# Scores from three bf16 parts in six row groups, logits from one fp32 copy, and new orders on every engine

## The chip, the cores and the metric

The kernel runs on the eight cores of one Trainium2 chip. Each core takes four of the 32 sequences ("batches" b = 0 to 3 below) and does all of the work on them; nothing is sent between cores. The time is that of the slowest core in device microseconds (us), the median of three runs. The engines of a core are TensorE (PE; its weight loads are listed as PEld), VectorE (DVE), ScalarE (ACT), GpSimd (POOL) and SyncE (SP, which here only issues DMAs). Each works through its own list of instructions in the order in which the kernel writes them, and semaphores order the engines against each other.

## What is computed

For x of 32 x 256 x 128 in fp32, cut to its steps:

```python
q, k, v = phi(x @ W_q), phi(x @ W_k), x @ W_v            # phi = elu + 1, 64 wide
u  = x + causal_linear_attention(q, k, v) @ W_o
xh = layernorm(u)                                        # no weights
r  = rotary(xh)                                          # 16 heads of 8
q, k, v = r @ Wq + bq, r @ Wk + bk, xh @ Wv + bv
attn = softmax(causal(q k^T / sqrt(8)))                  # per head, 256 x 256
x1 = layernorm(xh + (attn v) @ Wo + bo) * w1 + b1
gates = softmax(x1 @ gate_w + gate_b); the top two of 8 experts
y  = layernorm(x1 + sum over the two of gate * (x1 @ expert_w + expert_b)) * w2 + b2
out = layernorm(xh + y)
```

## The kernel before

**Stages.** The linear attention is done for two batches at a time (pair j): `lin_projections`, `feature_map`, `key_sums` (a scan along the tokens), `lin_scores`, `lin_mask`, `lin_values`, `lin_output` and `lin_residual`. Then each batch goes through `statistics0`, `moments0`, `root0`, `norm0` (which gives xh), `rotary` (which gives q_in), `inputs` (PE transposes of xh and q_in), `queries_keys`, and then the softmax attention, the output projection, the first norm with its affine, the gate, the experts and two more norms.

**Scores.** A head has only 8 features, so the scores of a head would use 8 of PE's 128 rows. The kernel uses more rows for precision: `high_parts` (ACT) rounds queries and keys to fp32r, `low_parts` (DVE) keeps what was rounded away, and `stack_rows` (SP) copies the parts by DMA into rows of `qk_st` so that one matmul sums three products: high by high, high by low and low by high. Each copy moves 256 KB; there are three for a batch. The unused rows hold zeros for queries and -1 for keys, and two of them (126 and 127) later receive the row maxima of the queries in two parts, so that a second pass gives the scores less their maximum.

**Units.** For a batch the scores are made twice, in 12 units each (4 groups of 4 heads by 3). `a_unit` (query by key, with the mask added by a bf16 matmul of `above_b`) feeds `maxima` on DVE; after half of the units `maxima_turned` (PE) turns the maxima, `maxima_high` (ACT) and `maxima_low` (DVE) split them, and `maxima_rows` (SP) copies them into `qk_st`. `b_unit` (key by query) feeds `exps` on ACT, `causal` on POOL zeroes the upper half, and `weighted` (PE) multiplies by the values. The first unit of a group in `a_unit` and the third in `b_unit` have four matmuls of 128 columns; each of the others has two of 256.

**Gate.** `x1_turned` transposes x1 on PE, `x1_high` (ACT) and `x1_low` (DVE) split it into two fp32r parts, `logits` takes both, and DVE goes on with `top_two`, `places`, `places_float`, `hits`, `gate_sum` and `gates`. `experts` has four units of two experts for a batch (ep 0 to 3), three fp32r products each. `combine` (DVE) adds the experts of ep 0 and 2, `gate_experts` (ACT) and `gated_sum` (POOL) those of 1 and 3, and `total` (DVE) joins the two; in the last batch `combine` does all four.

**What sets the order.** The calls on each engine stand in a fixed list. PE's list mixes `a_unit` of batch b + 1 with `b_unit` of batch b, so that DVE's maxima and ACT's exponentials run side by side. Score banks in PSUM: three for `a_unit` (two in the last batch), two for `b_unit`.

## Time and profile before

| what | value |
| --- | --- |
| time, median of 3 runs | 141.27 us (141.21 to 141.55) |
| the profiled execution's own time | 141.38 us |
| its span, first to last instruction on the slowest core | 139.8 us |
| spans of the eight cores | 137.2 to 139.8 us |
| busy: PE, DVE, ACT, POOL | 110.5, 98.7, 71.0, 69.2 us |

The profile follows the slowest core. PE's granted clock on this core is 2.4 GHz while PE works, but for a stretch between 21 and 25 us at 1.2 GHz, behind some 2 us in which PE had nothing to do; the mean clock of the span is 0.954 to 0.955 of full on three cores and 0.966 to 0.976 on the other five. A busy share is an average over stages: in the first third the engines take turns along one chain, in the middle PE always has a matmul running, and in the last quarter they take turns again. Where the text speaks of a start-to-start time, that is the distance between the starts of two instructions of a kind, which for PE is shorter than the duration of one, since matmuls overlap.

### The profile page before, as it was taken

The numbers are of one execution on the slowest core, as the hardware profiler recorded it, in microseconds if no ns is written. First come the engines' busy times: TensorE is split into PE (matmuls) and PEld (weight loads), VectorE is DVE, ScalarE is ACT, GpSimd is POOL, SyncE is SP. The second block draws the span as 40 slices with busy tenths as digits, with TensorE's granted clock in tenths as the row PEclk, the third lists the DMA queues.
The fourth block names the chain that finished last, engine by engine and source line by source line (L and its number), as shares of the span: only waits on it lengthen the run. The fifth ranks groups of instructions, "written<-read, shape, count | busy, mean of one in ns | idle before, by whom it ended". The sixth has DMA issues, their size and how long they took to land.

```text
span 139.8 us, 3445 instructions; the slowest of 8 cores (137.2 to 139.8 us)
## 1 busy us (share of the span) xinstructions
PE 110.5 (79%) x943; PEld 90.3 (65%) x953; DVE 98.7 (71%) x317; ACT 71.0 (51%) x181; POOL 69.2 (49%) x79
## 2 busy tenths in 40 slices
PE   0197948966989999999999999999987895987000
PEld 0064627644868887798787968989767794667000
DVE  3924687454999568558985696884876686887981
ACT  4043514342115876967575636567769757436050
POOL 7999100601995688333261964363858934233000
PEclk9999995999999999999999999999999999999655
DMA  1997100053500033000510000000000010000102
GB/s 38 272 270 250 46 0 7 8 142 93 178 34 4 9 92 142 2 7 13 165 57 0 12 0 0 5 7 2 2 5 0 0 42 5 0 0 0 40 0 77
DMA packets 5940, 7.08 MB, mean 51 GB/s; under 512 B 417, under 2 KB 4769, under 8 KB 5922
## 3 DMA queue, kind: packets, MB, share of 16 engines
q1 hardware_dynamic: 5778, 6.77, 16.0%
q10 hardware_dynamic: 144, 0.10, 0.5%
q8 instruction: 8, 0.13, 0.4%
q14 instruction: 10, 0.08, 0.2%
HBM read 3.07 MB, written 0.52 MB: 26 GB/s over the span
## 4 chain that ended last, share of the span: by engine, by line
PE 50%; DVE 22%; issue 12%; DMA 8%; ACT 4%; DVEq 1%; POOL 1%; SPq 0%; ACTq 0%; POOLq 0%
PE bank L634 5%; PE bank L591 5%; PE bank L655 5%; PE bank L596 5%; DMA qk_st<-hl 4%; PE bank L639 4%; DMA pack<-params 4%; DVE mx L1363 3%; PE bank L477 3%; PE bank L724 3%; DVE x_in L1474 2%; PE bank L558 2%; DVE st L1280 2%; PE bank L599 2%; PE bank L696 2%
## 5 line engine op out<-in xcount | busy, mean ns | idle before, releaser
L1363 DVE TENSOR_REDUCE mx<-bank 128x2 f32<-128x512 f32 (+1 forms) x48 | 30.5, 680 | 4.9 <-PE bank L591 2.6
L1008 ACT ACTIVATE shared<-bank 128x512 f32<-128x512 f32 x48 | 27.1, 596 | 13.4 <-PE bank L639 5.8
L1778 POOL TENSOR_SCALAR_AFFINE_SELECT shared<-shared 128x1024 f32<-128x1024 f32 x16 | 17.4, 1092 | 16.5 <-ACT shared L1008 16.5
L724 PE MATMUL bank<-w_hl,x_hl 128*128 128x256 f32 x96 | 15.6, 280 | 0.0
L596 PE MATMUL bank<-qk_st 126*128 126x256 f32 x64 | 13.8, 310 | 0.3 <-DVE mx L1363 0.3
L634 PE MATMUL bank<-qk_st 128*128 128x256 f32 x64 | 13.6, 312 | 0.0
L724 PEld LDWEIGHTS bank<-w_hl,x_hl 128*128 128x128 f32 x96 | 13.6, 188 | 0.0
L1065 ACT ACTIVATE ve<-mv,eps_tile 128x2 f32<-128x2 f32 x16 | 4.7, 295 | 14.6 <-DVE mv L1286 14.6
L591 PE MATMUL bank<-qk_st 126*128 126x128 f32 x64 | 12.0, 309 | 0.0
L655 PE MATMUL bank<-shared,v_aug 128*32 128x256 f32 x128 | 10.6, 390 | 0.7 <-POOL shared L1778 0.7
L1760 POOL MEMSET qk_st<- 128x4096 f32 x3 | 10.5, 3512 | 0.4 <-POOLq L1966 0.4
L1789 POOL TENSOR_TENSOR rot_c<-xh,pack 128x256 f32<-128x256 f32 x3 | 1.9, 634 | 17.3 <-DVE xh L1297 17.3
L596 PEld LDWEIGHTS bank<-qk_st 126*128 126x128 f32 x64 | 9.8, 191 | 1.0 <-issue 0.9
L722 PE MATMUL bank<-eb_st,ones_r 128*128 128x256 f32 x32 | 9.8, 307 | 0.7 <-DVE x_in L1474 0.7
L634 PEld LDWEIGHTS bank<-qk_st 128*128 128x128 f32 x64 | 9.3, 190 | 1.3 <-issue 1.2
L639 PE MATMUL bank<-qk_st 128*128 128x128 f32 x64 | 10.1, 280 | 0.0
L591 PEld LDWEIGHTS bank<-qk_st 126*128 126x128 f32 x64 | 9.7, 192 | 0.5
L1474 DVE SCALAR_TENSOR_TENSOR x_in<-bank,gate,x_in 128x128 f32<-128x128 f32 x32 | 8.9, 343 | 1.6 <-PE bank L724 1.5
L477 PE MATMUL bank<-shared,pack 128*64 128x256 f32 x16 | 3.9, 639 | 6.5 <-DMA pack<-params 6.5
L599 PE MATMUL bank<-above_b,ident_b 128*128 128x256 bf16 x32 | 9.1, 284 | 0.0
L639 PEld LDWEIGHTS bank<-qk_st 128*128 128x128 f32 x64 | 8.6, 192 | 0.2
L1349 DVE SCALAR_TENSOR_TENSOR hl<-bank,pack,hl 128x256 fp32r<-128x256 f32 x8 | 3.5, 480 | 5.4 <-ACT hl L975 5.4
(144 smaller groups left out, 254.1 us busy)
## 6 DMA issues: line engine op xcount, KB each, us to landing
qk_st<-hl SPq DMA_DIRECT2D x12, 256.0 KB
pack<-params SPq DMA_DIRECT2D x1, 780.0 KB, 11.8
pack<-params SPq DMA_DIRECT2D x1, 705.0 KB, 10.9
shared<-xt SPq DMA_DIRECT2D x2, 256.0 KB, 5.1
x_in<-x SPq DMA_DIRECT2D x2, 256.0 KB, 7.7
out<-u_lin SPq DMA_DIRECT2D x4, 128.0 KB, 1.9
pack<-params SPq DMA_DIRECT2D x1, 385.0 KB, 7.2
qk_st<-m_hl SPq DMA_DIRECT2D x16, 8.0 KB
```

Of the source, the lines that this page charges most:

```text
L591: last = mm(bank_[:, g * P:(g + 1) * P], q_st[i][0:ROW_MAX, h, 0:P], k_st[i][0:ROW_MAX, h, 0:P], start=False, stop=g == G - 1)
L596: mm(bank_[:, (g % 2) * T:(g % 2 + 1) * T], q_st[i][0:ROW_MAX, h, P:T], k_st[i][0:ROW_MAX, h, :], start=g % 2 == 0, stop=False)
L599: last = mm(own, ident_b[:, :], above_b[:, 0:2 * P].rearrange("p (g x) -> p g x", g=2), start=False, stop=True)
L634: last = mm(bank_[:, (g % 2) * T:(g % 2 + 1) * T], k_st[i][:, h, 0:P], q_st[i][:, h, :], start=True, stop=True)
L639: last = mm(bank_[:, g * P:(g + 1) * P], k_st[i][:, h, P:T], q_st[i][:, h, P:T], start=True, stop=True)
L655: mm(PV[rows, col:col + T], v_aug[b % 3][:, 0, h, :], probs[c % 2][:, 0:3:2, g, :], start=True, stop=False)
L724: last = mm(dst, x1_hl[b % 2][:, part, t * P:(t + 1) * P], w_hl[:, w_part, cols], start=False, stop=(part, w_part) == (0, 1))
L1008: run(dst, src, ACT.Exp, scale=SCALE).then_inc(b_used.sem, 1)
L1363: vec.tensor_reduce(dst, query_bank(b, slot)[:, :].rearrange("p (g x) -> p g x", g=heads), AX.X, ALU.max).then_inc(a_used.sem, 1)
L1474: vec.scalar_tensor_tensor(acc[:, t, k % 2, :], expert_bank(b, ep)[:, t * EW + i * D:t * EW + (i + 1) * D], gate[:, t, 2 * ep + i:2 * ep + ...
L1760: gp.memset(k_st[i][:, :, :].bitcast(F32), -1.0).then_inc(k_st_set.sem, 1)
L1778: gp.affine_select(out=blocks, in_=blocks, compare_op=ALU.is_ge, fill=0.0, base=0, pattern=[[0, 2 * G], [1, P]], channel_multiplier=-1).th ...
```

## The change

Queries and keys are split into three bf16 parts (high, middle, low) instead of two fp32r ones, and six products are kept instead of three (high-high, high-middle, middle-high, middle-middle, high-low, low-high). `qk_st` becomes bf16, half as large; rows 125 to 127 take the maxima in three bf16 parts. Each batch then has six DMA copies of 128 KB instead of three of 256 KB, and three small copies per half for the maxima instead of two. The rest after the high part is written by DVE in fp32 (`rest_parts`, two instructions as before), ACT makes the middle part (`middle_parts`, new), and DVE the low part (`low_parts`, now one instruction over 512 elements). The maxima are split on DVE before they are turned (`maxima_parts`, `maxima_rest`, `maxima_low`: four instructions on 16 elements for a half), PE turns 24 columns of bf16 at once, and ACT copies them (`maxima_copy`). The memsets of `qk_st` write half the bytes: -1.0058441162109375 is the fp32 word that reads as two bf16 -1.

`logits` takes one fp32 copy of x1 (`x1_copy` on ACT) instead of two parts, and the fp32r parts for the experts are made on POOL (`x1_parts`). `hits` compares the places without the cast to float. In the last batch ep 1 goes by ACT and POOL (`gate_experts`, `gated_sum`), `total` joins it, and the gate is made from exp * 1/sum (`last_shares`) and then the selection (`last_gates`). The loads at the start are in another order, with the weights of the gate and experts (section 3, 780 KB) behind the first batch's stack copies. The lists of all five engines are written anew. The core of the diff:

```diff
+HIGH, MIDDLE, LOW = range(3)
+PAIRS = ((HIGH, HIGH, 0), (HIGH, MIDDLE, 64), (MIDDLE, HIGH, 1), (MIDDLE, MIDDLE, 65), (HIGH, LOW, 2), (LOW, HIGH, 66))
...
+ROW_MAX = 125
+ROW_END = ROW_MAX + 3
+NSTACK = len(PAIRS)
+MINUS_ONES = -1.0058441162109375
...
+        parts = ring("parts", 2, [P, 6, T], BF16)
+        rest = sb("rest", [P, 2, T])
+        qk_st = ring("qk_st", 3, [P, H, 2, T], BF16)
...
-                sp.dma_start(rows[0], hl[k][:, 0:3:2, :].bitcast(F32)).then_inc(stack_landed[b].sem, 16)
-                sp.wait_ge(lo_ready.sem, lo_ready.at(b))
-                for dst, parts in ((rows[1], slice(0, 4, 3)), (rows[2], slice(1, 3))):
-                    sp.dma_start(dst, hl[k][:, parts, :].bitcast(F32)).then_inc(stack_landed[b].sem, 16)
+                for n, (qp, kp, row) in enumerate(PAIRS):
+                    if n == 1:
+                        sp.wait_ge(mid_ready.sem, mid_ready.at(b))
+                    elif n == 4:
+                        sp.wait_ge(lo_ready.sem, lo_ready.at(b))
+                    dst = qk_st[i][row:row + ROW_STEP * (HD - 1) + 1:ROW_STEP, :, :, :].rearrange("d h n t -> d (h n t)")
+                    sp.dma_start(dst, parts[k][:, qp:kp + 4:kp + 3 - qp, :]).then_inc(stack_landed[b].sem, 16)
...
             def maxima_rows(b, hf):
-                sp.wait_ge(mlo_ready.sem, mlo_ready.at(b, hf + 1))
-                for r in range(2):
-                    sp.dma_start(q_st[b % 3][ROW_MAX + r:ROW_MAX + r + 1, hf * HH:(hf + 1) * HH, :].bitcast(F32),
-                                 m_hl[hf][:, r, :].bitcast(F32)).then_inc(m_landed[hf].sem, 16)
+                sp.wait_ge(mT_copied.sem, mT_copied.at(b, hf + 1))
+                for r in range(3):
+                    sp.dma_start(q_st[b % 3][ROW_MAX + r:ROW_MAX + r + 1, hf * HH:(hf + 1) * HH, :],
+                                 m_rows[hf][r * HH:(r + 1) * HH, :]).then_inc(m_landed[hf].sem, 16)
...
             def maxima_turned(b, hf):
-                pe.wait_ge(a_used.sem, a_used.at(b, HALF * (hf + 1)))
+                pe.wait_ge(m_low_ready.sem, m_low_ready.at(b, hf + 1))
                 if hf == 1:
-                    pe.wait_ge(mlo_ready.sem, mlo_ready.at(b, 1))
+                    pe.wait_ge(mT_copied.sem, mT_copied.at(b, 1))
                 elif b + 1 < NB:
                     pe.wait_ge(v_stored.sem, v_stored.at(b + 1))
                 else:
-                    pe.wait_ge(mlo_ready.sem, mlo_ready.at(b - 1))
-                for t in range(NT):
-                    last = nc.tensor.transpose(MA[0:HH, t * P:(t + 1) * P], mx[b % 2][:, t, hf * HH:(hf + 1) * HH],
-                                               ident)
+                    pe.wait_ge(mT_copied.sem, mT_copied.at(b - 1))
+                for t in range(NT):
+                    last = mm(MA[0:3 * HH, t * P:(t + 1) * P], m_parts[hf][:, t, :, :].rearrange("p r h -> p (r h)"),
+                              ident_b[:, :], start=True, stop=True)
                 last.then_inc(mT_ready.sem, 1)
...
             def logits(b):
-                pe.wait_ge(x1_lo_ready.sem, x1_lo_ready.at(b))
-                for t in range(NT):
-                    for part in range(2):
-                        last = mm(chain_bank(b)[:, t * E:(t + 1) * E],
-                                  x1_hl[b % 2][:, part, t * P:(t + 1) * P].bitcast(F32), cut["w_gate"],
-                                  start=part == 0, stop=part == 1)
+                pe.wait_ge(x1T_ready.sem, x1T_ready.at(b))
+                for t in range(NT):
+                    last = mm(chain_bank(b)[:, t * E:(t + 1) * E], x1T[b % 2][:, t * P:(t + 1) * P], cut["w_gate"],
+                              start=True, stop=True)
                 last.then_inc(gl_ready.sem, 1)
...
+                if ep == 0:
+                    pe.wait_ge(x1_lo_ready.sem, x1_lo_ready.at(b))
...
+            def middle_parts(b):
+                act.wait_ge(rest_ready.sem, rest_ready.at(b))
+                run(parts[b % 2][:, MIDDLE:MIDDLE + 4:3, :], rest[:, :, :], ACT.Copy).then_inc(mid_ready.sem, 1)
...
+            def rest_parts(b):
+
+                if b >= 1:
+                    dve.wait_ge(lo_ready.sem, lo_ready.at(b - 1))
+                dve.wait_ge(hi_ready.sem, hi_ready.at(b))
+                for n in range(2):
+                    last = vec.scalar_tensor_tensor(rest[:, n, :], MA[:, n * T:(n + 1) * T], cut["b_qk"][:, n:n + 1],
+                                                    parts[b % 2][:, 3 * n + HIGH, :], ALU.add, ALU.subtract)
+                last.then_inc(rest_ready.sem, 1)
+
             def low_parts(b):
-
-                dve.wait_ge(hi_ready.sem, hi_ready.at(b))
-                if b >= 2:
-
-                    dve.wait_ge(stack_landed[b - 2].sem, stack_landed[b - 2].at(0))
-                for n in range(2):
-                    last = vec.scalar_tensor_tensor(
-                        hl[b % 2][:, 2 * n + 1, :], MA[:, n * T:(n + 1) * T], cut["b_qk"][:, n:n + 1],
-                        hl[b % 2][:, 2 * n, :].bitcast(F32), ALU.add, ALU.subtract)
-                last.then_inc(lo_ready.sem, 1)
+                dve.wait_ge(mid_ready.sem, mid_ready.at(b))
+                vec.tensor_tensor(parts[b % 2][:, LOW:LOW + 4:3, :], rest[:, :, :],
+                                  parts[b % 2][:, MIDDLE:MIDDLE + 4:3, :], ALU.subtract).then_inc(lo_ready.sem, 1)
...
+            def maxima_parts(b, hf):
+
+                m, part = mx[b % 2][:, :, hf * HH:(hf + 1) * HH], m_parts[hf]
+                dve.wait_ge(a_used.sem, a_used.at(b, HALF * (hf + 1)))
+                if b > 0:
+                    dve.wait_ge(mT_ready.sem, mT_ready.at(b - 1, hf + 1))
+                vec.tensor_copy(part[:, :, HIGH, :], m).then_inc(m_high_ready.sem, 1)
+
+            def maxima_rest(b, hf):
+                m, part = mx[b % 2][:, :, hf * HH:(hf + 1) * HH], m_parts[hf]
+                dve.wait_ge(m_high_ready.sem, m_high_ready.at(b, hf + 1))
+                vec.tensor_tensor(m_rest[:, :, :], m, part[:, :, HIGH, :], ALU.subtract).then_inc(m_rest_ready.sem, 1)
+                dve.wait_ge(m_rest_ready.sem, m_rest_ready.at(b, hf + 1))
+                vec.tensor_copy(part[:, :, MIDDLE, :], m_rest[:, :, :]).then_inc(m_middle_ready.sem, 1)
+
             def maxima_low(b, hf):
-                dve.wait_ge(mhi_ready.sem, mhi_ready.at(b, hf + 1))
-                if b > 0:
-                    dve.wait_ge(m_landed[hf].sem, m_landed[hf].at(b - 1))
-                vec.tensor_tensor(m_hl[hf][:, 1, :], MA[0:HH, 0:T], m_hl[hf][:, 0, :].bitcast(F32),
-                                  ALU.subtract).then_inc(mlo_ready.sem, 1)
+                part = m_parts[hf]
+                dve.wait_ge(m_middle_ready.sem, m_middle_ready.at(b, hf + 1))
+                vec.tensor_tensor(part[:, :, LOW, :], m_rest[:, :, :], part[:, :, MIDDLE, :],
+                                  ALU.subtract).then_inc(m_low_ready.sem, 1)
...
             def combine(b, ep):
-                first = ep * (2 if b == LAST else 1)
+                first = (0, None, 2, 4)[ep] if b == LAST else ep
...
+            def last_shares():
+                dve.wait_ge(ge_ready.sem, ge_ready.at(LAST))
+                dve.wait_ge(ginv_ready.sem, ginv_ready.at(LAST))
+                dve.wait_ge(gate_ready.sem, gate_ready.at(LAST - 1))
...
+                                  ALU.mult).then_inc(gsel_ready.sem, 1)
+
+            def last_gates():
+                dve.wait_ge(gsel_ready.sem, gsel_ready.at(LAST))
                 dve.wait_ge(sel_ready.sem, sel_ready.at(LAST))
-                dve.wait_ge(ge_ready.sem, ge_ready.at(LAST))
-                dve.wait_ge(gate_ready.sem, gate_ready.at(LAST - 1))
-                vec.tensor_tensor(gsel[:, :, :], ge[:, :, :], sel[:, :, :], ALU.mult).then_inc(gsel_ready.sem, 1)
+                dve.wait_ge(gated_ready.sem, gated_ready.at(LAST - 1))
+                vec.tensor_tensor(gate[:, :, :], gsel[:, :, :], sel[:, :, :], ALU.mult).then_inc(gate_ready.sem, 1)
...
+            def x1_parts(b):
+                pool.wait_ge(x1T_ready.sem, x1T_ready.at(b))
+                if b >= 2:
+                    pool.wait_ge(ex_ready.sem, ex_ready.at(b - 2))
+                gp.tensor_copy(x1_hl[b % 2][:, 0, :], x1T[b % 2][:, :]).then_inc(x1_hi_ready.sem, 1)
+                pool.wait_ge(x1_hi_ready.sem, x1_hi_ready.at(b))
+                gp.tensor_tensor(x1_hl[b % 2][:, 1, :], x1T[b % 2][:, :], x1_hl[b % 2][:, 0, :].bitcast(F32),
+                                 ALU.subtract).then_inc(x1_lo_ready.sem, 1)
```

**The orders.** On DVE, from the feature map of the first pair on, the scans (SCALAR_TENSOR_TENSOR from `ones_r`) and the products behind them stand before:

```order
L1265 TENSOR_TENSOR shared<-bank,pack 128x384 x2
L1257 SCALAR_TENSOR_TENSOR shared<-ones_r,shared 128x256
L1270 TENSOR_TENSOR shared<-shared 128x256
L1250 SCALAR_TENSOR_TENSOR shared<-shared 128x256 x2
L1274 TENSOR_SCALAR den<-bank 128x4
L1276 RECIPROCAL den_inv<-den 128x4
L1308 SCALAR_TENSOR_TENSOR u_lin<-bank,den_inv,x_in 128x128 x2
L1280 BN_STATS st_0<-u_lin 128x6 x2
L1286 BN_AGGR mv_0<-st_0 128x2 x2
L1257 SCALAR_TENSOR_TENSOR shared<-ones_r,shared 128x256
L1270 TENSOR_TENSOR shared<-shared 128x256
```

and now:

```order
L1281 SCALAR_TENSOR_TENSOR shared<-ones_r,shared 128x256
L1289 TENSOR_TENSOR shared<-bank,pack 128x384 x2
L1294 TENSOR_TENSOR shared<-shared 128x256
L1274 SCALAR_TENSOR_TENSOR shared<-shared 128x256 x2
L1281 SCALAR_TENSOR_TENSOR shared<-ones_r,shared 128x256
L1298 TENSOR_SCALAR den<-bank 128x4
L1300 RECIPROCAL den_inv<-den 128x4
L1294 TENSOR_TENSOR shared<-shared 128x256
L1332 SCALAR_TENSOR_TENSOR u_lin<-bank,den_inv,x_in 128x128 x2
L1304 BN_STATS st_0<-u_lin 128x6 x2
L1310 BN_AGGR mv_0<-st_0 128x2 x2
L1332 SCALAR_TENSOR_TENSOR u_lin<-bank,den_inv,x_in 128x128 x2
```

The scan of pair 0 moved ahead of the masks, and scan and product of pair 1 moved ahead of the first residual (u_lin); behind it the residual of batch 1 now stands ahead of the first norm.

On DVE, from the third unit of batch 0's maxima (mx) on, before:

```order
L1363 TENSOR_REDUCE mx<-bank 128x4
L1363 TENSOR_REDUCE mx<-bank 128x2 x2
L1363 TENSOR_REDUCE mx<-bank 128x4
L1363 TENSOR_REDUCE mx<-bank 128x2
L1370 TENSOR_TENSOR m_hl<-bank,m_hl 8x256
L1363 TENSOR_REDUCE mx<-bank 128x2
L1363 TENSOR_REDUCE mx<-bank 128x4
L1363 TENSOR_REDUCE mx<-bank 128x2 x2
L1363 TENSOR_REDUCE mx<-bank 128x4
```

and now, from the first unit on:

```order
L1388 TENSOR_REDUCE mx<-bank 128x4
L1388 TENSOR_REDUCE mx<-bank 128x2 x2
L1388 TENSOR_REDUCE mx<-bank 128x4
L1388 TENSOR_REDUCE mx<-bank 128x2 x2
L1397 CAST m_parts<-mx 128x2x8
L1310 BN_AGGR mv_3<-st_3 128x2 x2
L1402 TENSOR_TENSOR m_rest<-mx,m_parts 128x16
L1404 CAST m_parts<-m_rest 128x2x8
L1409 TENSOR_TENSOR m_parts<-m_rest,m_parts 128x2x8
L1388 TENSOR_REDUCE mx<-bank 128x4
L1388 TENSOR_REDUCE mx<-bank 128x2 x2
L1388 TENSOR_REDUCE mx<-bank 128x4
```

The split of the maxima (m_parts, m_rest) stands right behind the sixth unit, with one aggregate of batch 3 between, where before one instruction (m_hl) came after the eighth.

On SP's queue, from the second load of parameters on, before:

```order
L383 DMA pack<-params 128x1410
L383 DMA pack<-params 128x1560
L410 DMA qk_st<-hl 8x32x256
L413 DMA qk_st<-hl 8x32x256
L413 DMA qk_st<-hl 8x16x512
L410 DMA qk_st<-hl 8x32x256
L413 DMA qk_st<-hl 8x32x256
L413 DMA qk_st<-hl 8x16x512
L419 DMA qk_st<-m_hl 1x8x256 x4
L393 DMA shared<-expert_b 1x1024
```

and now:

```order
L396 DMA pack<-params 128x1410
L396 DMA pack<-params 128x770
L402 DMA x_in<-x 128x4x128
L426 DMA qk_st<-parts 8x32x256 x5
L426 DMA qk_st<-parts 8x16x512
L396 DMA pack<-params 128x1560
L406 DMA shared<-expert_b 1x1024
L426 DMA qk_st<-parts 8x32x256 x5
L426 DMA qk_st<-parts 8x16x512
L432 DMA qk_st<-m_rows 1x8x256 x6
```

The 1560-wide section and `expert_b` moved between the stack copies of batches 0 and 1, and each batch has six copies.

## Rows read from the trace of the kernel before

**Rows 1.** Stages: stretch, length, busy PE, PEld, DVE, ACT, POOL; clock, DMA, GB/s

```profile
34.00:44.00 10.00, 9.31 (x68) 7.86 (x69) 9.25 (x21) 1.30 (x4) 9.22 (x6) 1.00 0.26 79
44.00:60.00 16.00, 15.92 (x162) 13.46 (x163) 10.95 (x20) 12.95 (x27) 9.34 (x12) 1.00 0.18 54
60.00:80.00 20.00, 20.00 (x194) 17.27 (x197) 14.57 (x34) 13.14 (x28) 8.92 (x10) 1.00 0.14 43
80.00:99.80 19.80, 19.34 (x203) 16.51 (x202) 14.80 (x54) 11.41 (x31) 10.49 (x13) 1.00 0.02 4
```

**Rows 2.** DVE's waits, 44 to 99.8 us: total, times, longest

```profile
DVE m_hl L1370 <- ACT m_hl L992: 2.6, 4, 1.3
DVE mx L1363 <- PE bank L599: 2.1, 3, 1.1
DVE mx L1363 <- PE bank L591: 2.0, 3, 1.4
DVE rd L1377 <- PE bank L669: 1.8, 3, 1.1
DVE lg L1415 <- PE bank L696: 1.4, 1, 1.4
```

**Rows 3.** Chain that ended last: start, its share, line, matmuls; three stretches

```profile
65.50 0.24 PE bank L634 x2
66.10 0.40 PE bank L639 x4
...
72.61 0.22 PE bank L588
...
78.15 0.84 PE bank L696 x8
```

**Rows 4.** Groups by line, 44 to 99.8 us: count; busy us, mean ns; idle before

```profile
L596 PE MATMUL bank<-qk_st 126*128 126x256 f32 x44 | 9.3, 308 | 0.0
L639 PE MATMUL bank<-qk_st 128*128 128x128 f32 x56 | 8.9, 281 | 0.0
```

**Rows 5.** Weight loads of the whole span: busy us, mean ns, idle before

```profile
L591 PEld LDWEIGHTS bank<-qk_st 126*128 126x128 f32 x64 | 9.7, 192 | 0.5
L599 PEld LDWEIGHTS bank<-above_b,ident_b 128*128 128x128 bf16 x32 | 3.1, 97 | 1.4
```

**Rows 6.** Timeline of the start: start, length; idle before in brackets

```profile
12.54 1.02 DVE L1265 TENSOR_TENSOR shared<-bank,pack 128x384 f32<-128x384 f32 x2 [2.19 <-PE bank L494]
14.61 0.75 DVE L1250 SCALAR_TENSOR_TENSOR shared<-shared 128x256 f32<-128x256 f32 x2
27.27 1.52 SPq L413 DMA_DIRECT2D qk_st<-hl  x2
33.83 0.38 PE L588 MATMUL bank<-above_b,ident_b 128*128 128x512 bf16 x1 [1.11 <-DMA qk_st<-hl]
34.71 4.88 DVE L1363 TENSOR_REDUCE mx<-bank 128x4 f32<-128x512 f32 x8 [0.64 <-PE bank L591]
43.84 0.69 PE L634 MATMUL bank<-qk_st 128*128 128x256 f32 x4
```

**Rows 7.** Groups by line, the durations used: busy us, mean ns

```profile
L965 ACT ACTIVATE xqT<-bank 128x512 f32<-128x512 f32 x4 | 2.4, 600 | 5.0 <-PE bank L552 5.0
L1257 DVE TENSOR_TENSOR_SCAN shared<-ones_r,shared 128x256 f32<-128x256 f32 x2 | 1.3, 670 | 0.0
L1370 DVE TENSOR_TENSOR m_hl<-bank,m_hl 8x256 fp32r<-8x256 f32 x8 | 3.2, 405 | 2.6 <-ACT m_hl L992 2.6
L1450 DVE RECIPROCAL ginv<-gsum 128x2 f32<-128x2 f32 x4 | 0.7, 166 | 0.4
```

**Rows 8.** Timeline of the last batch's gate and experts

```profile
123.62 1.03 PE L696 MATMUL bank<-pack,x_hl 128*128 128x8 f32 x8 [0.48 <-DVE x_hl L1407]
124.83 0.17 DVE L1415 TENSOR_TENSOR lg<-bank,pack 128x16 f32<-128x16 f32 x1
128.78 3.70 DVE L1474 SCALAR_TENSOR_TENSOR x_in<-bank,gate,x_in 128x128 f32<-128x128 f32 x14
```

482 lines of the change are left out of this document (248 added, 234 removed).

## The prediction

> **What bounds the kernel now.** I read the busy times by stage first. The reader is to see that PE is the limit only in the middle: between 44 and 99.8 us a matmul is running for 15.92 of 16.0, 20.00 of 20.0 and 19.34 of 19.8 us [rows 1]. Before that, from 34 to 44 us, DVE is the limit with 9.25 of 10 us; it takes the maxima of batch 0, eight in 4.88 us or 0.61 us a unit [rows 6]. After it and before 34 us no engine is full, and the time is a chain of single steps.
>
> Busy is not yet full speed, so I went to the chain next. There a matmul of 128 columns against 128 fp32r weights takes 0.40/4 = 0.10 us, one of 256 columns 0.24/2 = 0.12 us, and a bf16 one of 512 columns 0.22 us, which is 0.055 us for 128 columns and 0.11 us for 256 [rows 3]. So the short ones don't go at the pace of their columns; the weight load sets theirs. One load lasts 192 ns with fp32r and 97 ns with bf16 [rows 5].
>
> DVE's waits come last: in the 55.8 us of PE's stage DVE is busy for 10.95 + 14.57 + 14.80 = 40.3 us [rows 1] and idle for 15.5. Of this, 2.1 + 2.0 + 1.8 + 1.4 = 7.3 us end with a PE instruction and 2.6 us with ACT's copy of the maxima [rows 2]; 5.6 us are smaller waits.
>
> **The change, PE's stage.** Outside the lists, PE has the same units. Of the matmuls with 256 columns, 44 are recorded in `a_unit` there, and 56 of those with 128 in `b_unit` [rows 4], that is 11 groups of the one and 14 of the other, so 25 x 4 = 100 of each length. 100 short ones save 0.10 - 0.055 = 0.045 us each, 4.5 us, if the load of bf16 weights no longer shows; 100 long ones save 0.01 each, 1.0 us. `logits` has half of its passes: 0.84/2 = 0.4 us [rows 3], twice, 0.8. PE's floor for the stage falls from 55.8 to 49.5 us. The bounds of the 4.5: nothing, if the load still shows in full, and 4.5, since columns have to be moved; I take 4.5, since the bf16 load is half as long.
>
> A rule stands against this. The Trainium skill (TensorE: Matmul & The Clock Gate, section Back-to-back issue gap) says that a stream of pairs of load and matmul with 128 columns settles at about 81 ns a pair. No run here shows a bf16 pair of this length. By the rule the short ones would save 1.9 us and not 4.5.
>
> DVE gets work in the same stage. `low_parts` is one more instruction over 512 elements: two over 384 take 1.02 us [rows 6], so about 0.65, twice, 1.3 us. The split of the maxima is four small instructions at about 0.17 us (the reciprocal in [rows 7]) with some 0.1 between, since each waits for the one before: 0.95 us, against 0.405 for the one on `m_hl` [rows 7]; seven halves, 3.8 us, bounds 2 (no gaps) to 5. What leaves is `x1_low`, an instruction of the size of that on `m_hl`, twice, 0.8 us, and the 2.6 us of waiting for ACT. DVE needs 40.3 + 1.3 + 3.8 - 0.8 = 44.6 us, with the 5.6 us of small waits 50.2. So DVE's floor is now as high as PE's, and the stage can't give PE's whole 6.3 us. I leave a fifth of the 7.3 us of waits for PE in place: 51.6 us, a gain of 4.2. ACT has the middle part more, 0.6 us (the 512 elements in [rows 7]), twice, and lies at 12.95 of 16 us in the first stage [rows 1]; I cost it at nothing, as its two weight casts move out to the start; without that cover it is another 1.2 us.
>
> **The start.** Two things come later there. First, DVE's scan of pair 0 (0.67 us [rows 7]) goes into the 2.19 us in which DVE waits ahead of the masks [rows 6], which shortens the chain; but scan and product of pair 1 (0.67 + 0.4) now stand ahead of the first residual, and pair 1's features can't start before 14.61 us, as ACT brings them then [rows 6]. So the gain isn't had and the loss is: about +1.0 us at the rotary (bounds +0.4, the plain difference, and +1.1). Second, the chain to the stack: high, rest, then middle on ACT 0.6 us and low on DVE 0.65, new steps of some 1.4 us with their hand-overs. At present two copies take 1.52 us to issue [rows 6], and PE waits for the data, 1.11 us to 33.83 [rows 6]. The bytes are the same, 768 KB; now four of the six copies are away before the low part is there. I take the landing as no later behind the high part than now (bounds -0.5, and +1.5, two more issues of 0.76 us each left at the end). What is late next is DVE: `low_parts(1)` and the norm of batch 2 stand ahead of its first maximum, and the second batch's chain has the same two new steps. I take +1.7 us for the first maximum at 34.71 [rows 6], between +1.0 and +2.4.
>
> From there to the first `b_unit` at 43.84 [rows 6] DVE has 12 units at 0.61, as before, and two splits of 0.95 in place of two of 0.4, less what moved out (norm and statistics of batch 3 in part): +0.7. PE waits there for the second split, since `maxima_turned(0, 1)` stands ahead of `b_unit(0, 0, 0)`. So the middle begins 2.4 us later. The halved memsets on POOL and DVE cost and bring nothing: they lie under the loads.
>
> **The end.** Here a chain over ACT, DVE and PE leads from the last x1 to the gate. `logits(3)` takes 1.03 us at present and now half, and `x1_low` with its hand-over goes: about 1.1 us less until the logits at 124.83 [rows 8]. But DVE works through other instructions then, so I count 0.6 of it. The parts for `experts(3)` now come from POOL behind `gated_sum(2, 1)`; they come later, but the gate is last there. `combine(3)`: 14 of its 16 instructions take 3.70 us, 0.26 each [rows 8]; four go to ACT, 1.05 us, and `total` comes in, 0.4, with a wait for ACT's share that I put at the same size as what the casts no longer cost DVE: 0.6 less. Of the two instructions fewer per batch for batches 1 and 2 I count 0.4. Together -1.6 us (bounds 0 and -3).
>
> **The sum.** The profiled execution took 141.38 us, 1.6 of it outside its span, and the median of the runs is 0.1 below that. 141.4 + 2.4 (start) - 4.2 (middle) - 1.6 (end) = 138.0; taken to the median, 137.9 us, 2.4% less than before.
>
> **Rivals.** *All of PE's gain is had* (0.20). For it: DVE waited for PE, and PE is faster. Then the middle takes some 50 us, -5.8; with the start at its lower +1.7: 135.7.
>
> *Pairs of load and matmul at 0.077 us* (0.17), halfway between the columns' 0.055 and now 0.10 [rows 3]: the short ones save 2.3 us, PE's floor is 51.7, and I take 53 us for the stage: 139.4. The rule above would land here.
>
> *Weight loads no shorter in effect* (0.06): the change then does not do what it says for the short ones; 1.0 + 0.8 are left: 140.4. Against it: 192 and 97 ns [rows 5].
>
> *DVE becomes the bound* (0.14), the case on the other side. Place: 44 to 60 us and on; DVE's 44.6 us keep all of their other waits, 7.3 + 5.6: 57.5 us, where there are 55.8 now. Time: 141.4 + 2.4 + 1.7 - 1.6 = 143.9. It decides from 55.0 us on, that is when 4.8 of the 7.3 us of waits stay. For it: PE's list must match DVE's, and each wait of PE for a split (`maxima_turned` waits for the fourth small instruction now) comes back to DVE as a late unit. Against it: DVE ran at 9.25 of 10 us where it was the limit [rows 1].
>
> **How the numbers follow.** My forecast has 0.43, with a range of its own from 136.6 to 139.4. A measurement of this kernel can tell about 0.3% from no change, here 0.4 us. Faster holds the first four cases but for the upper ends of two, and no difference lies between them and the last: faster 0.79, same 0.07, slower 0.14. The range from 134.3 to 141.7 leaves out the lower half of the first rival (0.08) and nearly all of the last (0.12).
>
> **What would show it.** Right: short score matmuls at some 0.055 us in the chain; PE's first wait of note between 46 and 100 us named after DVE's splits; first maximum near 36.4 and first `b_unit` near 46 us; DVE above 85% busy in the middle; the context of batch 2 turned (99.8 us now) near 98. Wrong: a first maximum before 35 or after 38 us (start), a middle over 54 us with DVE idle for PE (loads) or PE idle for DVE (bound), an end from there on that is not shorter than 40 us. What would upset it most is a list that lets PE run into the splits over and over.

## The result, and the profile after

The changed kernel takes 150.37 us (median of 4 runs, 150.28 to 151.04), the kernel before in the same session 141.41: the ratio is 1.062 [1.057, 1.066]. The forecast of 137.9 us and its range, 134.3 to 141.7, were wrong, and wrong in sign. (Some executions take one to three per cent longer, with a lower clock on some cores; the ratios here and below and the times given for e3 and e5 leave them out, but the profile of e5 in the table below is of such an execution.)

The profiled execution of after is shown by its slowest core, core 0, with a span of 148.8 us. First the groups of the page: line, engine, operation, output and inputs; then busy us and mean ns of one; then idle us before them and what ended the idle time.

```profile
L1388 DVE TENSOR_REDUCE mx<-bank 128x2 f32<-128x512 f32 (+1 forms) x48 | 30.9, 685 | 6.8 <-PE bank L604 5.4
L1397 DVE CAST m_parts<-mx 128x16 bf16<-128x16 f32 x8 | 8.6, 1076 | 0.9 <-DVE mx L1388 0.7
L626 PE MATMUL bank<-ident_b,m_parts 128*24 128x128 bf16 x16 | 2.4, 237 | 9.3 <-DVE m_parts L1409 9.2
```

A cast of 16 elements per partition takes 1076 ns in the mean, and TensorE stands idle for 9.2 us ahead of the transposition of the split maxima. The same three things by stage, for core 0 (stretch, length, busy PE, PEld, DVE, ACT, POOL; granted clock, DMA, GB/s), which answers to [rows 1]:

```profile
34.00:44.00 10.00, 5.67 (x37) 3.86 (x37) 7.32 (x14) 0.76 (x2) 5.21 (x7) 0.83 0.46 138
44.00:60.00 16.00, 12.54 (x111) 8.98 (x112) 14.69 (x31) 9.25 (x19) 4.20 (x5) 0.79 0.04 11
60.00:80.00 20.00, 16.12 (x176) 12.10 (x171) 15.95 (x30) 11.56 (x24) 9.79 (x10) 0.91 0.23 63
80.00:100.00 20.00, 17.83 (x192) 13.41 (x196) 18.73 (x59) 10.99 (x28) 9.72 (x14) 1.00 0.06 16
```

Where TensorE was busy for 15.92 of 16 us it now is for 12.54, with VectorE at 14.69. So VectorE looks like the bound. It is not its work that fills it, as the timeline from 41 us shows (start, length, line, operation; idle before in brackets):

```profile
41.73 0.72 POOL L1845 TENSOR_TENSOR q_in<-rot_c,rot_t 128x256 f32<-128x256 f32 x1 [0.20 <-POOL rot_t L1840]
41.89 4.08 DVE L1397 CAST m_parts<-mx 128x16 bf16<-128x16 f32 x1
42.39 1.80 POOL L1808 MEMSET qk_st<- 128x2048 f32 x1
42.40 3.57 DVE L1310 BATCH_NORM_AGGREGATE mv<-st 128x2 f32<-128x6 f32 x2
44.13 1.80 POOL L1804 MEMSET qk_st<- 128x2048 f32 x1
46.07 0.17 DVE L1402 TENSOR_TENSOR m_rest<-mx,m_parts 128x16 f32<-128x16 f32 x1
46.35 0.18 DVE L1404 CAST m_parts<-m_rest 128x16 bf16<-128x16 f32 x1
46.63 0.17 DVE L1409 TENSOR_TENSOR m_parts<-m_rest,m_parts 128x16 bf16<-128x16 f32 x1
```

The cast begins at 41.89 and ends at 41.89 + 4.08 = 45.97. GpSimd's second fill ends at 44.13 + 1.80 = 45.93, or 45.94 without the rounding, 0.03 us ahead of the cast's end, and that 0.03 stands behind nearly every wait of this kind. The same cast form a few lines on takes 0.18 us. The statistics behind it in the queue are drawn long as well, though they only stand behind the cast (begun under a fill with no cast ahead of them, in before, they took 0.15 to 0.18 us). So the reader's sign is this: a VectorE instruction that is far too long for its size and ends together with a GpSimd instruction.

I went through all VectorE instructions that ended within 0.06 us of the end of a GpSimd instruction beside them, and added up what each was longer than the shortest of its form, without the statistics that only stand behind a cast. That is 2.5 us on each core of the kernel before, and 11.3 to 14.3 us on the cores of after, most of it in the four instructions of the split.

TensorE's granted clock falls behind such a wait. These rows of the chain of core 0 (start, its share, line, matmuls) are from before the long cast and from behind it:

```profile
39.56 0.23 PE bank L604 x4
39.79 0.22 PE bank L609 x2
...
41.89 4.09 DVE m_parts L1397
...
50.09 0.63 PE bank L604 x4
50.72 0.43 PE bank L609 x2
```

At first four matmuls of 128 columns take 0.23 us and two of 256 take 0.22, at the upper level of 2.4 GHz; after TensorE had stood idle behind the cast, two of 256 take 0.43 us, at 1.2 GHz. The mean granted clock from 44 to 60 us is 0.79, against 1.00 in [rows 1]. It is below 0.95 in this stretch on six of the eight cores of after, and on none of before.

The table below gives the stages by VectorE's 48 maxima, as the mean over the eight cores of each profiled execution in us: start of the first maximum, then to the 13th, 25th, 37th and last (twelve to an element of the batch), from the last to the end, and the end. "GpSimd" are the waits counted as above, least and most of the cores.

```
                           first  13th  25th  37th  last   end  total  GpSimd
before                      33.0   7.6  14.9  16.3  19.3  46.9  138.1  2.5
after                       35.8  12.2  16.7  17.9  16.4  45.6  144.6  11.3-14.3
e1 split behind             36.4   8.5  22.7  16.3  20.7  48.7  153.2  1.9-3.2
e2 pool order               36.6  10.3  18.3  17.6  15.8  45.6  144.3  10.6-11.7
e5 one row                  36.4   8.2  16.8  14.8  16.6  45.3  138.1  3.4-3.5
e9a split unread            36.0  11.5  15.9  17.7  16.8  45.8  143.8  10.3-14.8
e9b reductions unread       36.5   9.9  15.2  15.5  16.3  45.2  138.6  3.8
e6 bf16, old orders         34.7   7.4  15.0  15.9  18.6  47.0  138.6  2.8
```

In the mean over cores after is 6.5 us behind before, and on its slowest core 9. How much a core waits depends on where its GpSimd happens to be: on cores 0, 4, 5 and 7 the first cast meets the two fills and takes 3.4 to 4.1 us, on the others no cast takes over 2.4. The spans lie between 140.7 and 148.8 us, where before they lay between 137.2 and 139.8.

### The profile page after: what moved, and what is told of

It reads as the page before. It is cut to its first block, busy times and chain, and to the rows that moved or that the text cites. A ratio compares the mean times of both kernels' runs of the same rounds, so it can differ in the third digit from the quotient of the medians.

```text
span 148.8 us, 3516 instructions; the slowest of 8 cores (140.7 to 148.8 us)
## 1 busy us (share of the span) xinstructions
PE 106.4 (71%) x927; PEld 77.9 (52%) x937; DVE 109.8 (74%) x334; ACT 73.9 (50%) x189; POOL 66.2 (44%) x88
## 4 chain that ended last, share of the span: by engine, by line
PE 35%; DVE 33%; issue 15%; DMA 7%; ACT 4%; SPq 2%; DVEq 2%; POOL 1%; ACTq 0%; POOLq 0%
DVE mx L1388 9%; DVE m_parts L1397 6%; PE bank L737 4%; DMA qk_st<-parts 3%; DMA pack<-params 3%; PE bank L490 2%; PE bank L609 2%; DVE st L1304 2%; PE bank L668 2%; DVE m_rest L1402 2%; PE bank L647 2%; PE bank L735 2%; PE bank L604 2%; PE bank L571 2%; SPq L426 2%
## 5 line engine op out<-in xcount | busy, mean ns | idle before, releaser
L609 PE MATMUL bank<-qk_st 125*128 125x256 bf16 x64 | 13.6, 300 | 0.4 <-DVE mx L1388 0.2
L647 PE MATMUL bank<-qk_st 128*128 128x256 bf16 x64 | 11.4, 277 | 0.1
L1009 ACT ACTIVATE m_rows<-bank 24x256 bf16<-24x256 f32 x8 | 3.0, 371 | 13.2 <-PE bank L626 12.9
L1397 DVE CAST m_parts<-mx 128x16 bf16<-128x16 f32 x8 | 8.6, 1076 | 0.9 <-DVE mx L1388 0.7
L626 PE MATMUL bank<-ident_b,m_parts 128*24 128x128 bf16 x16 | 2.4, 237 | 9.3 <-DVE m_parts L1409 9.2
L1857 POOL TENSOR_TENSOR shared<-xh,pack 128x256 f32<-128x256 f32 x4 | 2.9, 731 | 13.1 <-DMA pack<-params 13.1
L1072 ACT ACTIVATE shared<-bank,gate 128x128 f32<-128x128 f32 x28 | 7.9, 369 | 0.3 <-PE bank L737 0.2
L604 PE MATMUL bank<-qk_st 125*128 125x128 bf16 x64 | 7.2, 242 | 1.2 <-DVE mx L1388 0.8
L1310 DVE BATCH_NORM_AGGREGATE mv<-st 128x2 f32<-128x6 f32 x32 | 7.3, 375 | 0.9
L735 PEld LDWEIGHTS bank<-eb_st,ones_r 128*128 128x128 f32 x32 | 6.0, 188 | 2.9 <-issue 2.7
```

What stands on the lines that cost most here:

```text
L604: last = mm(bank_[:, g * P:(g + 1) * P], q_st[i][0:ROW_MAX, h, 0:P], k_st[i][0:ROW_MAX, h, 0:P], start=False, stop=g == G - 1)
L609: mm(bank_[:, (g % 2) * T:(g % 2 + 1) * T], q_st[i][0:ROW_MAX, h, P:T], k_st[i][0:ROW_MAX, h, :], start=g % 2 == 0, stop=False)
L647: last = mm(bank_[:, (g % 2) * T:(g % 2 + 1) * T], k_st[i][0:ROW_END, h, 0:P], q_st[i][0:ROW_END, h, :], start=True, stop=True)
L735: mm(dst, ones_r[:, 0:P], eb_st[:, cols], start=True, stop=False)
L1072: last = run(gated[:, 2 * n + i, t, :], expert_bank(b, ep)[:, t * EW + i * D:t * EW + (i + 1) * D], ACT.Copy, scale=gate[:, t, 2 * ep + i: ...
L1397: vec.tensor_copy(part[:, :, HIGH, :], m).then_inc(m_high_ready.sem, 1)
```

## The experiments

**The two queues (e4) and GpSimd's order (e2).** Two single moves in the changed kernel.

```diff
 stack copies of the first two elements: (HIGH, MIDDLE) and (MIDDLE, MIDDLE)
-sp.dma_start(dst, parts[k][...])
+nc.scalar.dma_start(dst, parts[b][...])      # behind middle_parts(b) on ScalarE
```

> The changed kernel with two of the six stack copies of the first two elements issued by ScalarE, and four by SyncE. If the first maximum is late because six copies are issued one after the other by SyncE (5.07 us against 2.5 for three before), the first maximum comes 1.3 us earlier on every core and the time falls by about that, to 149.1. If the landing hangs on the DMA engines or the parts themselves, no change: 150.4; if ScalarE's issue time delays its own work as much, no gain either.

Measured: 151.86 us, 1.073 [1.065, 1.080], and the first maximum at 38.1 us in the mean, 2.3 later than in after. Neither the gain nor "no change" came.

```profile
25.59 3.78 SPq L428 DMA_DIRECT2D qk_st<-parts  x4
27.29 2.13 ACTq L1007 DMA_DIRECT2D qk_st<-parts  x2
36.90 0.38 PE L603 MATMUL bank<-above_b,ident_b 128*128 128x512 bf16 x1 [0.87 <-DMA qk_st<-parts]
```

On core 4, two copies occupy ScalarE for 2.13 us, and the data come 11.3 us after the first issue (36.90 - 25.59); in after it was 9.75 us on that core. In the mean over cores it is 11.2 against 9.5 us, although the last of the six copies is issued 3.2 us behind the first, and no longer 4.5. So the issue by SyncE isn't the only bound of the landing. Which other it is, I did not settle.

```diff
 rotary(1)
-with_biases(0)
 rotary(2)
 key_constants(2)
 query_constants(2)
 causal(0, 0)
+with_biases(0)
```

> The changed kernel with one line moved: GpSimd's with_biases(0), which waits for section 3 until 36 us, stands behind causal(0, 0) instead of ahead of rotary(2), so that the fills of the third stack run in GpSimd's idle time. Theory A: the 4.0 us waits of the first split, seen at 39 to 46 us on cores 0, 4, 5 and 7, vanish; the other waits stay; the slowest core is then one like core 1 (145.5 us span, without that wait), so 146 to 147.5 us. Theory B (late start and orders): no change, 149.8 to 151.

Measured: 147.51 us, 1.042 [1.035, 1.049]. The fills now lie under the maxima, as on core 4:

```profile
38.32 1.80 POOL L1808 MEMSET qk_st<- 128x2048 f32 x1
40.06 1.80 POOL L1804 MEMSET qk_st<- 128x2048 f32 x1
40.67 1.22 DVE L1397 CAST m_parts<-mx 128x16 bf16<-128x16 f32 x1
```

The maxima read PSUM, and run on under the fill; the cast meets only its last 1.2 us. The time is what theory A gave for this move, at the upper edge of its 146 to 147.5. The waits of 4 us are gone, though this one of 1.2 us came in their place, and 10.6 to 11.7 us of waits are left.

**The split behind the transposition (e1).**

```diff
-vec.tensor_copy(part[:, :, HIGH, :], m)                              # and the rest, middle and low
+run(m_rows[hf][:, HIGH, :], MA[0:HH, 0:T], ACT.Copy)                 # ScalarE, from PSUM
+vec.tensor_tensor(MA[0:HH, 0:T], MA[0:HH, 0:T], m_rows[hf][:, HIGH, :], ALU.subtract)
+run(m_rows[hf][:, MIDDLE, :], MA[0:HH, 0:T], ACT.Copy)
+vec.tensor_tensor(m_rows[hf][:, LOW, :], MA[0:HH, 0:T], m_rows[hf][:, MIDDLE, :], ALU.subtract)
```

> The changed kernel (150.4 us) with one edit: the maxima are transposed first, as fp32, as in the kernel before, and split in three bf16 parts behind that, by two ScalarE copies and two VectorE subtractions that each read one operand from PSUM, where the changed kernel does two casts and two subtractions of 128x16 from SBUF to SBUF. Theory A (VectorE's SBUF-only instructions wait until GpSimd's running instruction ends; the four split instructions lose 8.5 us on core 1 and 11.3 us on core 0 that way): the waits go, TensorE no longer waits for the split, and the time falls by 8 to 10 us to 140.5 to 142.5. Theory B (the loss is in the new orders and in the later start, and the long casts lie where VectorE would have waited anyway): at most 3 us fall away, 147.5 or more.

The instructions' places in the three lists move with them. Measured: 157.35 us, 1.112 [1.105, 1.119]. Both theories missed. The waits on GpSimd are gone, as A had it (1.9 to 3.2 us), and yet the kernel is 7 us slower than after. Its second element takes 22.7 us in the mean. VectorE's timeline of core 7 there, and one line of its waits (total, times, longest):

```profile
58.65 0.42 DVE L1404 TENSOR_TENSOR bank<-bank,m_rows 8x256 f32<-8x256 f32 x1 [1.19 <-ACT m_rows L1006]
61.56 0.41 DVE L1409 TENSOR_TENSOR m_rows<-bank,m_rows 8x256 bf16<-8x256 f32 x1 [1.90 <-ACT m_rows L1010]
65.03 0.42 DVE L1404 TENSOR_TENSOR bank<-bank,m_rows 8x256 f32<-8x256 f32 x1 [1.26 <-ACT m_rows L1006]
```

```profile
DVE bank L1404 <- ACT m_rows L1006: 8.0, 6, 2.4
```

Each split now passes from TensorE to ScalarE to VectorE to ScalarE to VectorE, and each of them stands in its own order until the other comes. So this kernel took away one cost and put in another, and said nothing on what the first was worth. That these 8.0 us of waits are what made it slower is argued, not shown: no run took them away alone. It does show a form: a subtraction that reads PSUM and one SBUF operand kept its 0.41 us.

**One row of maxima (e5).**

```diff
-mm(MA[0:3 * HH, ...], m_parts[hf][:, t, :, :], ident_b, ...)      # behind four split instructions on VectorE
+nc.tensor.transpose(MA[0:HH, ...], mx[b % 2][:, t, hf * HH:(hf + 1) * HH], ident)
-run(m_rows[hf][:, :], MA[0:3 * HH, 0:T], ACT.Copy)                # 3 rows, 3 copies
+run(m_rows[hf][:, :], MA[0:HH, 0:T], ACT.Copy)                    # 1 row, 1 copy
```

> The changed kernel, in its own orders, with the maxima as one bf16 row: TensorE transposes the fp32 maxima, ScalarE copies them as bf16, one copy sets the row. The same row maximum is subtracted from every score of a row and drops out of the softmax, so its rounding does not alter what is computed. All four split instructions of each half go, and with them every wait on GpSimd that they had (8.5 to 11.3 us) and TensorE's waits for the split; nothing else is moved, and no instruction is added. Theory A (waits on GpSimd): 140 to 143 us. Theory B (orders and late start): 147 or more. The run before this one, which put the split behind the transposition, took the waits away (3.1 us are left of 14) and was still slower, at 157, with a stretch of 22 us for the second element that had taken 16.5; by theory C that came of VectorE standing at its subtractions for ScalarE's copies (8.0 us) and is not part of this kernel, so A holds here; if theory D is right (the new orders need the split's place to keep the engines in step), it is 150 or more here too.

Measured: 0.992 [0.985, 0.999] of before, 140.8 us. Theories B and D fall: orders and late start are all still there, and with the split 9.6 us are gone. But e5 takes away more than waits: the four instructions, TensorE's waiting for them, and two of the three copies.

**The split that nobody reads (e9a, e9b).** Both are e5 with the four instructions put back at their places, on tiles that no other engine and no DMA reads. In e9b each is a reduction over an axis of one element.

```diff
 e9a
+vec.tensor_copy(part[:, :, HIGH, :], m)
+vec.tensor_tensor(m_rest[:, :, :], m, part[:, :, HIGH, :], ALU.subtract)
+...
 e9b
+vec.tensor_reduce(part[:, :, HIGH, :], m.unsqueeze(3), AX.X, ALU.max)
+vec.tensor_reduce(m_rest[:, :, :], part[:, :, HIGH, :].unsqueeze(3), AX.X, ALU.max)
+...
```

> The kernel with one maximum row (140.6 us, VectorE waits on GpSimd 3.5 us per core), and beside it the four split instructions of the changed kernel (cast, subtraction, cast, subtraction, 128x16, from SBUF to SBUF) at their places in VectorE's order, whose results nobody reads: no DMA, no transposition and no engine waits for them. Theory A: they wait on GpSimd as in the changed kernel (8 to 11 us more on each core), and the time is 147 to 150. If only TensorE's waiting for the split cost the time (it stands in the queue ahead of the next scores), nothing waits here, and it is 141 to 143.

> The same as the run with the unread split, with each of the four instructions written as a reduction over an axis of one element (128x16, from SBUF to SBUF, same places, same signals), a form that never waited for GpSimd in the runs so far (the reduction of 128x2x8 to 128x2 took 134 to 160 ns at all of 57 times under a GpSimd instruction). Theory A: waits on GpSimd stay at 3.5 us, and the time is that of the kernel with one maximum row plus the work itself, 141 to 144; at least 5 us under the run with the casts. If the work and its hand-overs cost the time, and not the waits, both runs are alike, within 1.5 us.

Measured: e9a 148.48 us (146.92 to 149.13), e9b 141.01 us (140.21 to 142.62), 0.995 [0.991, 0.999]. With four times of e9a I give no interval for it, but each lies above all ten of e9b. The same number of instructions of the same size, at the same places, with no reader: 7.5 us apart. The groups of core 1, first of e9a, then of e9b:

```profile
L1396 DVE CAST m_parts<-mx 128x16 bf16<-128x16 f32 x8 | 9.0, 1128 | 0.6
L1401 DVE TENSOR_TENSOR m_rest<-mx,m_parts 128x16 f32<-128x16 f32 x8 | 2.7, 344 | 0.6
```

```profile
L1396 DVE TENSOR_REDUCE m_parts<-mx 128x16 bf16<-128x16 f32 x8 | 1.3, 166 | 0.6
L1401 DVE TENSOR_REDUCE m_rest<-m_parts 128x16 f32<-128x16 bf16 x8 | 1.3, 164 | 0.5
L1403 DVE TENSOR_REDUCE m_parts<-m_rest 128x16 bf16<-128x16 f32 x8 | 1.4, 170 | 0.8
L1408 DVE TENSOR_REDUCE m_parts<-m_parts 128x16 bf16<-128x16 bf16 x8 | 1.3, 166 | 0.4
```

Of the 256 reductions of e9b on eight cores 192 began while a GpSimd instruction ran, and none took over 0.172 us. Of the 256 split instructions of after 113 began so, and took 0.58 us in the median and 4.08 at most.

In the timeline of e9a and of e9b the first cast and the first reduction stand at the same point of the program, under GpSimd's rotary of the third element:

```profile
41.15 0.72 POOL L1844 TENSOR_TENSOR q_in<-rot_c,rot_t 128x256 f32<-128x256 f32 x1 [0.20 <-POOL rot_t L1839]
41.50 3.89 DVE L1396 CAST m_parts<-mx 128x16 bf16<-128x16 f32 x1
41.81 1.80 POOL L1807 MEMSET qk_st<- 128x2048 f32 x1
43.56 1.80 POOL L1803 MEMSET qk_st<- 128x2048 f32 x1
```

```profile
40.34 0.64 POOL L1835 TENSOR_TENSOR rot_c<-xh,pack 128x256 f32<-128x256 f32 x1
40.49 0.17 DVE L1396 TENSOR_REDUCE m_parts<-mx 128x16 bf16<-128x16 f32 x1
40.76 0.17 DVE L1401 TENSOR_REDUCE m_rest<-m_parts 128x16 f32<-128x16 bf16 x1
```

And in the stage from 44 to 60 us TensorE's clock is at 0.79 in e9a and at 1.00 in e9b, both on core 1:

```profile
44.00:60.00 16.00, 13.01 (x115) 9.58 (x116) 14.65 (x32) 9.36 (x19) 4.10 (x4) 0.79 0.04 10
```

```profile
44.00:60.00 16.00, 13.95 (x158) 9.89 (x158) 14.36 (x32) 10.05 (x22) 9.27 (x10) 1.00 0.19 53
```

VectorE is as busy in both, but in e9b TensorE gets 158 matmuls done where it was 115. So on this core the clock falls with the waits and stays up without them. Over all cores it is below 0.95 in this stage on six of eight in after and on one in e9b. The waits cost 7.5 us with what they bring about; that TensorE and the three copies really wait for the split, in after, adds 150.4 - 148.5 = 1.9 us, as far as two sessions can be set side by side; and the work of the split itself cannot be told from nothing (0.995 against 0.992).

**The halves apart (e3, e6, e7, e8).** e6 is the kernel before, in its orders, with the bf16 half and one row of maxima; e3 has the second half alone, e8 both; e7 has only the one row, in fp32r. e8 has the same instructions as e5, in the old orders.

```diff
 e6, on the kernel before
-hl = ring("hl", 2, [P, 4, T], F32R)
+parts = ring("parts", 2, [P, 6, T], BF16)        # rest, middle and low as in after; six copies
 e3, on the kernel before
-x1_high on ScalarE, x1_low on VectorE, logits in two passes, places_float
+x1_copy on ScalarE, x1_parts on GpSimd, logits in one pass
 e7, on the kernel before
-m_hl = ring("m_hl", 2, [HH, 2, T], F32R)
+m_hl = ring("m_hl", 2, [HH, 1, T], F32R)         # no maxima_low
```

> The kernel before, in its own orders, with the bf16 half of the change alone (three parts, six row groups, six copies), and the maxima as one bf16 row. TensorE's scores get shorter as in the changed kernel, VectorE loses its 0.41 us subtraction per half, the stacks land later. Theory A: the middle gives 4 us, the start takes 2.4, VectorE's relief gives 0.5: 138 to 140. Theory D (the gain needs the new orders): 141.5 to 144.

> The kernel before (141.4 us) with only the second half of the change in its own orders: logits from one fp32 copy, the x1 parts made by GpSimd, no cast of the places, early shares, the last experts split three ways. As predicted: 1.0 to 1.6 us faster, 139.8 to 140.4. Rival: GpSimd's new x1 parts make VectorE's small SBUF instructions of the routing wait (1.4 us at the comparison for hits and 0.8 at the gates in the changed kernel), and the end gives nothing back or loses: 141.4 to 143.

> The bf16 half with one maximum row and the second half (logits from one fp32 copy, no cast of places, early shares, last experts split) in the orders of the kernel before. If the halves add up and the second half is worth 1 to 1.6: that much under the run with the bf16 half alone. If GpSimd's x1 parts cost the routing's VectorE instructions as much as the logits save: the same as that run.

> The kernel before with the maxima as one fp32r row instead of two; nothing of the change is in it. VectorE loses eight subtractions of 0.41 us and its waits for ScalarE's copy (2.6 us in the middle), the row lands some 1 us sooner. If TensorE bounds the middle: 140.5 to 141.4. If VectorE's chain of maxima bounds it: 138 to 139.5.

Measured: e6 1.004 [0.999, 1.010], e7 1.006 [1.001, 1.011], e8 1.001 [0.995, 1.007]. Of e3 one time is left to compare (140.67 us, beside 141.5 for before), which decides nothing; its end takes 46.9 us from the last maximum, as in before, so nothing is seen of the 1 to 1.6 us either. e8 cannot be told from e6, which was the rival's forecast for it. In the old orders the shorter matmuls give 1.3 us between the first maximum and the last (56.9 against 58.2 in the table), and the later stack takes 1.7. So my 138 to 140 for e6 was wrong. The new orders do not simply add the missing gain: from the first maximum to the last e8 and e5 both take 56.4 us, in e5 the first comes 2.0 us later and the end behind the last is 2.6 us shorter, and the ratios of the two, 1.001 and 0.992, have intervals that overlap. e7 says that the second row of maxima cost the kernel before nothing.

**Without the split, and GpSimd's order (e11, e12).** e11 is e5 with the move of e2. e12 also gives the first of GpSimd's two `x1_parts` instructions to ScalarE.

```diff
 e11, on e5
-with_biases(0) ahead of rotary(2)
+with_biases(0) behind causal(0, 0)
 e12, on e11
-gp.tensor_copy(x1_hl[b % 2][:, 0, :], x1T[b % 2][:, :])
+run(x1_hl[b % 2][:, 0, :], x1T[b % 2][:, :], ACT.Copy)
```

> The kernel with one maximum row, and GpSimd's with_biases(0) behind causal(0, 0), as in the run that moved it alone. There it was worth 2.9 us, by theory A because the fills of the third stack no longer lay under the first split. Without a split there is nothing under the fills: no change from 140.6, 140 to 141.3. If the move helps in another way (the rotation of the third element earlier), 138 to 139.5.

> The kernel with one maximum row and GpSimd's moved with_biases(0) (0.991 of the kernel before), and the first of GpSimd's two x1 instructions of each element given to ScalarE. By theory A the routing's small VectorE instructions then meet fewer GpSimd instructions: the 1.7 us at the hits and 0.8 at the gates of each core get shorter by 1 us or more, and the end by as much: 139 to 140, 0.98 to 0.99 of before. If the end hangs on the experts and ScalarE instead, no change against 0.991.

Measured: e11 0.991 [0.986, 0.996], no different from e5: without a split the place of the fills is worth nothing, as theory A had it. e12 1.005 [1.001, 1.010]: the waits on GpSimd fell from 3.45 to 3.2 us only, and nothing was gained; it ran on another chip than e11, so I can't say whether the move cost the 1.4% between them. The best version is thus e11 or e5, 0.8 to 0.9% below before, with intervals that only just leave out no change, and some 6.7% faster than the change.

## Why the prediction was wrong, step by step

**The step that failed** is "The split of the maxima is four small instructions at about 0.17 us [...] 0.95 us", with 3.8 us for seven halves and bounds of 2 and 5. The work was sized right: in e9b the four instructions of eight halves are busy for 1.3 + 1.3 + 1.4 + 1.3 = 5.3 us, and with the idle time before them of 2.3 us that is 0.95 us per half. What was missing is a wait that no semaphore makes. In after the same four instructions are busy for 16.6 us on core 0 (8.6 of it in the first cast), 2.1 us per half before any hand-over. The reciprocal in [rows 7], from which I took 0.17 us, is a form that did not wait; I priced an instruction by its size alone, and not by its kinds of operands and by the engine beside it. In kernel time the runs put 7.5 us on these waits (e9a against e9b).

A rule would have told it. The Trainium skill (SBUF — State Buffer, section SBUF: two separate sides) says that VectorE and GpSimd share one pair of SBUF ports as an exclusive lock, which VectorE needs for an instruction in a two-port mode, or with two SBUF inputs against a GpSimd instruction that reads SBUF: whichever starts second blocks until the other's whole instruction is done. The Trainium skill (VectorE: DVE Perf Modes, section The perf-mode tier table) gives an fp32 copy out of SBUF a faster mode, which takes both read ports, and a reduction none. This case's traces agree: the cast out of SBUF waited for fills and for GpSimd's other instructions (0.94 us under a mask; 3.89 under a sum and two fills, so through more than one instruction), the reduction never (0.17 us). By that rule the split would have been priced by GpSimd's instructions in the stage, and they are long: the mask takes 1.13 us, a fill 1.80.

**The terms by the forecast's own marks.** The forecast cut the time at the first `b_unit` (43.84 us on core 4 of before) and at the turned context of batch 2 (99.8 us there). The same three stretches as means over the eight cores, in us, the lower rows as differences to before:

```
                             to first b_unit   to context 2   to the end   span
before                            42.1             56.0          40.0      138.1
forecast                          +2.4             -4.2          -1.6       -3.4
after                             +6.4             -0.3          +0.4       +6.5
e9b reductions unread             +4.0             -3.7          +0.2       +0.5
e5 one row                        +3.4             -3.7          +0.3        0.0
e6 bf16, old orders               +1.2             -0.9          +0.2       +0.5
e8 both halves, old orders        +0.8             -1.5          +1.4       +0.7
```

So after lies 6.0 us behind e9b, 2.4 of it ahead of the first `b_unit` and 3.4 in the middle. And e9b, without these waits, is still 3.9 us behind the forecast, mostly by two more misses, at the start and at the end.

**The middle** (-4.2 us). The parts on TensorE were right: four short score matmuls take 0.22 to 0.23 us in the chain at the upper clock, 0.055 to 0.058 each, and long ones 0.11. The rule of the Trainium skill that stood against it, 81 ns a pair (TensorE: Matmul & The Clock Gate, section Back-to-back issue gap), does not hold for these rows. In e9b, where the split's work is kept and its waits are not, the stretch gains 3.7 us, near the 4.2; in after the gain is gone. The same matmuls in the old orders gain 0.9 to 1.5, so the size of the gain there hangs on the orders, and these take 2.6 us at the start for the 2.2 that they give here (e5 beside e8).

**The start** (+2.4 us) was too small, and this is a second miss. The delay of 1.0 us that I took at the rotary came: in the mean the first issue of the stack is at 25.5 us, where it was at 24.5. But I took the landing of the stack as no later behind the high part than now, with +1.5 as the bound. It takes 9.5 us from the first issue in the mean and had taken 7.7, and the last issue lies 4.5 us behind the first, where it lay 1.7. On core 4 of after:

```profile
24.30 5.07 SPq L426 DMA_DIRECT2D qk_st<-parts  x6
34.05 0.38 PE L601 MATMUL bank<-above_b,ident_b 128*128 128x512 bf16 x1 [2.49 <-DMA qk_st<-parts]
```

So the first maximum comes 2.8 us later in the mean (35.8 against 33.0), on cores from 34.3 to 37.5, where I had 1.7; in e6, with the orders of before, it is 1.7. For the 12 maxima of the first element I had +0.7; e9b has +2.3, of which e5, without a split, has 0.6: the two splits show there nearly whole.

**The end** (-1.6 us) did not come, a third miss: the stretch takes 40.4 us in after and 40.2 in e9b, where it took 40.0. (From the last maximum it is 1.3 us shorter, 45.6 against 46.9, but that lies ahead of the forecast's mark.) On core 4 the two savings came as sized: from the turned context of the last batch to its logits on VectorE it takes 7.6 us and no longer 8.1, and from the first `combine` to the end 11.1 and no longer 11.55. But the stretch between them takes 4.85 us, where it took 3.4. `total` of batch 2 (at 123.74 us) and the statistics behind it stood ahead of the logits (124.83) in before; in after they stand behind `top_two`, from 129.63 to 131.02 us, in the chain to the gate. My sum had no term for that. In the old orders the second half gains nothing at the end either (e3 +0.1, e8 +1.4 us).

**The rivals.** I had one on the slow side, in which VectorE is the bound at 143.9 us, with 0.14. The side came, and one sign of the forecast (TensorE's first wait named after the splits) did too; but its mechanism was that VectorE keeps its other waits for TensorE, and what came is that its own instructions grew. Two of my signs of being wrong came as well: a middle over 54 us with TensorE idle for VectorE (55.7 us in the mean; 9.2 us of idle time before the turned splits on core 0), and an end of not less than 40 us. The list that lets TensorE run into the splits, which I named as what would upset it most, is the 1.9 us between e9a and after. VectorE's share above 85% in the middle, which I had named as a sign that I was right, was reached for the same reason (14.69 + 15.95 + 18.73 of 56 us): busy time holds these waits.

## What to carry to other kernels

Before putting small instructions on VectorE, look at what GpSimd runs in that stretch: a cast or a two-operand instruction that reads only SBUF can last as long as GpSimd's instruction beside it, whatever its own size, and the profile books that as busy. Give such steps a form that was not held up (an operand in PSUM, or a reduction over an axis of one), or take them out; here a row maximum that drops out of the softmax needed no split at all. And when an experiment takes away the suspected cost and the kernel still gets slower, look for what it put in its place before giving up the theory: e1 alone would have spoken against the right one.
